# Silu and sigmoid written with tanh in a Mamba layer, and its preparation steps spread over the slots

### What is the reference?

```python
x = x + 0.5 * moe(layernorm(x))          # "FFN a", 8 experts, top 2
x = x + mamba_block(layernorm(x))        # the change is here
x = x + 0.5 * moe(layernorm(x))          # "FFN b"
x = ...                                  # second layer: sorted experts, windowed attention, experts

def mamba_block(x):
    h = layernorm(x) * gamma + beta
    xi, z = split(h @ in_proj_w)                     # 256 channels each
    xi = silu(causal_conv4(xi) + conv_b)
    dt, B, C = split(xi @ x_proj_w)                  # 8, 16, 16
    dt = softplus(dt @ dt_proj_w + dt_proj_b)
    h_t = exp(dt_t * A) * h_{t-1} + dt_t * xi_t * B_t   # scan over 512 steps, 16 states per channel
    y = sum_n(h_t * C_t) + xi * D
    g = gelu((y * silu(z)) @ out_proj_w) @ glu_w + glu_b
    return g[:, :128] * sigmoid(g[:, 128:]) + x
```

### Which lines change?

Silu(z) becomes (tanh(z/2) + 1) * z, which is twice the silu, and the factor of a half goes into the weights behind it: w_out, w_x (a quarter for the columns of B, since u enters the scan twice), D, and the linear half of the gated unit's weights and bias. Sigmoid likewise becomes tanh(G/2) + 1. ScalarE now only writes the tanh; VectorE does the addition and the product, in four new operations of 128x512 per sequence (z2, z3, u0, u1), while the gate of the tail stays one operation. The convolution's bias moves into its first tap. The tanh of u is written into the buffer du. Six small operations of GpSimd and one of VectorE halve the constants once. The slots of the preparation are new: it begins two slots earlier, and the projections with their readers are about two slots apart. The expert stream "a" does two steps instead of one in the two slots 29 and 30.

```diff
--- before.py
+++ after.py
@@ -468,11 +468,12 @@
 
     vec_ld, mat_ld = S.dma("m_vectors_loaded", 5), S.dma("m_weights_loaded", 9)
     zeroed = S.count("m_zeroed", 1, ("ones", "one_r", "b_two", "b_hi", "b_at_lo", "b_lo"))
+    halved = S.count("m_weights_halved", 1, ("w_out", "w_x", "w_b", "w_glu", "b0", "b1"))
     rows_T, a_exp = S.count("m_rows_turned"), S.count("m_a_exp")
-    ready = S.count("m_consts_ready", 1, ("cols", "a"))
-    pd = S.count("m_prep_dve", NSEQ, ("stats", "mv", "h", "c03", "c02", "c01", "c00", "c13", "c12", "c11", "c10", "sp0", "sp1"))
+    ready = S.count("m_consts_ready", 1, ("cols", "half_d", "a"))
+    pd = S.count("m_prep_dve", NSEQ, ("stats", "mv", "h", "z2", "z3", "c03", "c02", "c01", "c00", "c13", "c12", "c11", "c10", "u0", "u1", "sp0", "sp1"))
     pq = S.count("m_prep_pool", NSEQ, ("eps", "eps2", "neg", "rs", "one", "nm", "du0", "du1"))
-    pa = S.count("m_prep_act", NSEQ, ("out", "skip", "e2", "e3", "u0", "u1", "x", "v0", "a0", "x0", "v1", "a1", "x1", "l0", "l1"))
+    pa = S.count("m_prep_act", NSEQ, ("out", "t2", "t3", "skip", "t0", "t1", "x", "v0", "a0", "x0", "v1", "a1", "x1", "l0", "l1"))
     pp = S.count("m_prep_pe", NSEQ, ("T", "in2", "in3", "in0", "in1", "x", "dt0", "dt1"))
     kept = S.dma("m_rows_kept", NSEQ)
     b_ld, c_ld = [S.dma(f"m_b{r}_spread", END) for r in range(RB)], [S.dma(f"m_c{r}_spread", END) for r in range(RB)]
@@ -486,10 +487,12 @@
 
 
 
-    PREP_PE = (13, 15, 16, 17, 20, 24, 25, 26)
-    PREP_ACT = (12, 14, 15, 16, 21, 23, 24, 25, 25, 25, 26, 26, 26, 27, 27)
-    PREP_DVE = (9, 9, 14, 18, 18, 19, 19, 21, 21, 22, 22, 28, 28)
-    PREP_POOL = (10, 28, 28)
+
+
+    PREP_PE = (10, 12, 14, 16, 19, 24, 25, 26)
+    PREP_ACT = (9, 12, 14, 16, 20, 22, 24, 25, 25, 25, 26, 26, 26, 27, 27)
+    PREP_DVE = (7, 7, 11, 13, 15, 17, 17, 17, 18, 20, 20, 20, 21, 22, 23, 28, 28)
+    PREP_POOL = (8, 28, 28)
     TAIL_PE, TAIL_ACT, TAIL_DVE, TAIL_POOL = (5, 6, 8), (5, 6, 8), (1, 1, 7, 9), (2, 2, 10)
     SLOTS = range(-NJ, END + 11)
 
@@ -540,6 +543,16 @@
         eng.wait_ge(zeroed.sem, zeroed.at(0, "ones"))
         eng.tensor_copy(ones[:], ones_f[:]).then_inc(zeroed.sem)
         eng.wait_ge(mat_ld.sem, mat_ld.at(8))
+        eng.tensor_scalar(w_out[:], w_out[:], 0.5, None, ALU.mult).then_inc(halved.sem)
+        eng.tensor_scalar(w_x[:], w_x[:], 0.5, None, ALU.mult).then_inc(halved.sem)
+        eng.wait_ge(halved.sem, halved.at(0, "w_x"))
+        eng.tensor_scalar(w_x[:, :, RANK:RANK + NST], w_x[:, :, RANK:RANK + NST], 0.5, None, ALU.mult).then_inc(halved.sem)
+        eng.tensor_scalar(w_glu[:, 0:D], w_glu[:, 0:D], 0.5, None, ALU.mult).then_inc(halved.sem)
+        eng.wait_ge(halved.sem, halved.at(0, "w_glu"))
+        eng.tensor_scalar(b_glu[0:1, 0:D], b_glu[0:1, 0:D], 0.5, None, ALU.mult).then_inc(halved.sem)
+        eng.wait_ge(halved.sem, halved.at(0, "b0"))
+        eng.tensor_scalar(b_glu[LO:LO + 1, 0:D], b_glu[LO:LO + 1, 0:D], 0.5, None, ALU.mult).then_inc(halved.sem)
+        eng.wait_ge(halved.sem, halved.at(0, "b1"))
         eng.memset(b_two[:].bitcast(F32), 0.0).then_inc(zeroed.sem)
         eng.wait_ge(zeroed.sem, zeroed.at(0, "b_two"))
         eng.tensor_copy(b_two[0:1, :], b_glu[0:1, :]).then_inc(zeroed.sem)
@@ -597,9 +610,11 @@
                 eng.wait_ge(mat_ld.sem, mat_ld.at(8))
             XM.wait(eng)
             eng.matmul(XM.psum[:], w_in[:, c * P:(c + 1) * P], hT[:], start=True, stop=True).then_inc(pp.sem)
-            XM.free = (pa.sem, pa.at(s, f"e{c}")) if c >= NH else (pd.sem, pd.at(s, f"c{c}0"))
-            yield
-        eng.wait_ge(pa.sem, pa.at(s, "u1"))
+            XM.free = (pd.sem, pd.at(s, f"z{c}" if c >= NH else f"c{c}0"))
+            yield
+        if s == 0:
+            eng.wait_ge(halved.sem, halved.at(0, "b1"))
+        eng.wait_ge(pd.sem, pd.at(s, "u1"))
         XM.wait(eng)
         for h in range(NH):
             x = eng.matmul(XM.psum[0:XW, :], w_x[:, h, :], u[q][:, h, :], start=h == 0, stop=h == NH - 1)
@@ -621,6 +636,12 @@
             x = eng.activation(xm[:, k, :], x_at(s)[:, k, :], ACT.Identity, bias=nm[:, 1, k:k + 1], scale=rs[:, 1, k:k + 1])
         x.then_inc(pa.sem)
         yield
+        for h in range(NH):
+            if h == 0 and s >= 2:
+                eng.wait_ge(tq.sem, tq.at(s - 2, "y21"))
+            eng.wait_ge(pp.sem, pp.at(s, f"in{NH + h}"))
+            eng.activation(sz[q][:, h, :], XM.psum[:], ACT.Tanh, scale=0.5).then_inc(pa.sem)
+            yield
         if s >= 2:
             eng.wait_ge(tq.sem, tq.at(s - 2, "fin"))
         for k in range(NT):
@@ -628,16 +649,10 @@
         x.then_inc(pa.sem)
         yield
         for h in range(NH):
-            if h == 0 and s >= 2:
-                eng.wait_ge(tq.sem, tq.at(s - 2, "y21"))
-            eng.wait_ge(pp.sem, pp.at(s, f"in{NH + h}"))
-            eng.activation(sz[q][:, h, :], XM.psum[:], ACT.Silu).then_inc(pa.sem)
-            yield
-        for h in range(NH):
-            if s == 0 and h == 0:
-                eng.wait_ge(ready.sem, ready.at(0, "cols"))
+            if s >= 2 and h == 0:
+                eng.wait_ge(db_done.sem, db_done.at((s - 1) * NJ - 1))
             eng.wait_ge(pd.sem, pd.at(s, f"c{h}0"))
-            eng.activation(u[q][:, h, :], u[q][:, h, :], ACT.Silu, bias=cols[:, CB + h:CB + h + 1]).then_inc(pa.sem)
+            eng.activation(du[q][:, h, :], u[q][:, h, :], ACT.Tanh, scale=0.5).then_inc(pa.sem)
             yield
         if s >= 1:
             eng.wait_ge(kept.sem, kept.at(s - 1))
@@ -645,8 +660,6 @@
         eng.copy(xdb[:], XM.psum[0:XW, :]).then_inc(pa.sem)
         yield
         for h in range(NH):
-            if s >= 2 and h == 0:
-                eng.wait_ge(db_done.sem, db_done.at((s - 1) * NJ - 1))
             eng.wait_ge(pp.sem, pp.at(s, f"dt{h}"))
             eng.activation(dt[q][:, h, :], XM.psum[:], ACT.Identity, bias=cols[:, DB + h:DB + h + 1]).then_inc(pa.sem)
             yield
@@ -674,16 +687,24 @@
         eng.wait_ge(pp.sem, pp.at(s, "T"))
         eng.tensor_scalar(hT[:], XM.psum[:], cols[:, GAM:GAM + 1], cols[:, BET:BET + 1], ALU.mult, ALU.add).then_inc(pd.sem)
         yield
+        for h in range(NH):
+            eng.wait_ge(pa.sem, pa.at(s, f"t{NH + h}"))
+            eng.scalar_tensor_tensor(sz[q][:, h, :], sz[q][:, h, :], 1.0, XM.psum[:], ALU.add, ALU.mult).then_inc(pd.sem)
+            yield
         for h in range(NH):
             for k in reversed(range(TAPS)):
                 back, cv = TAPS - 1 - k, u[q][:, h, :]
                 if back == 0:
                     eng.wait_ge(pp.sem, pp.at(s, f"in{h}"))
-                    eng.tensor_scalar(cv, XM.psum[:], conv_w[:, h, k:k + 1], None, ALU.mult).then_inc(pd.sem)
+                    eng.tensor_scalar(cv, XM.psum[:], conv_w[:, h, k:k + 1], cols[:, CB + h:CB + h + 1], ALU.mult, ALU.add).then_inc(pd.sem)
                 else:
                     eng.wait_ge(pd.sem, pd.at(s, f"c{h}{k + 1}"))
                     eng.scalar_tensor_tensor(cv[:, back:], XM.psum[:, 0:SEQ - back], conv_w[:, h, k:k + 1], cv[:, back:], ALU.mult, ALU.add).then_inc(pd.sem)
                 yield
+        for h in range(NH):
+            eng.wait_ge(pa.sem, pa.at(s, f"t{h}"))
+            eng.scalar_tensor_tensor(u[q][:, h, :], du[q][:, h, :], 1.0, u[q][:, h, :], ALU.add, ALU.mult).then_inc(pd.sem)
+            yield
         for h in range(NH):
             eng.wait_ge(pa.sem, pa.at(s, f"l{h}"))
             eng.scalar_tensor_tensor(dt[q][:, h, :], dt[q][:, h, :], 0.0, du[q][:, h, :], ALU.max, ALU.add).then_inc(pd.sem)
@@ -721,7 +742,7 @@
             if s >= 1 and i == 0:
                 eng.wait_ge(td.sem, td.at(s - 1, "go1"))
             eng.wait_ge(tp.sem, tp.at(s, f"gl{i}"))
-            eng.activation(sg[:, 2 * i:2 * i + 2, :], G[:, :, D:2 * D], ACT.Sigmoid).then_inc(ta.sem)
+            eng.activation(sg[:, 2 * i:2 * i + 2, :], G[:, :, D:2 * D], ACT.Tanh, scale=0.5).then_inc(ta.sem)
             yield
 
     def tail_dve(eng, s):
@@ -734,7 +755,7 @@
             if i == 0:
                 eng.wait_ge(*o_free(s))
             eng.wait_ge(ta.sem, ta.at(s, f"sg{i}"))
-            eng.tensor_tensor(o_at(s)[:, 2 * i:2 * i + 2, :], G[:, :, 0:D], sg[:, 2 * i:2 * i + 2, :], ALU.mult).then_inc(td.sem)
+            eng.scalar_tensor_tensor(o_at(s)[:, 2 * i:2 * i + 2, :], sg[:, 2 * i:2 * i + 2, :], 1.0, G[:, :, 0:D], ALU.add, ALU.mult).then_inc(td.sem)
             yield
 
     def decay(eng, J):
@@ -815,6 +836,8 @@
             if v == -NJ:
                 eng.wait_ge(rows_T.sem, rows_T.at(0))
                 eng.tensor_copy(cols[:], XM.psum[:, 0:8]).then_inc(ready.sem)
+                eng.wait_ge(ready.sem, ready.at(0, "cols"))
+                eng.tensor_scalar(cols[:, DV:DV + NH], cols[:, DV:DV + NH], 0.5, None, ALU.mult).then_inc(ready.sem)
                 eng.wait_ge(a_exp.sem, a_exp.at(0))
                 eng.tensor_scalar(a_neg[:], a_neg[:], -1.0, None, ALU.mult).then_inc(ready.sem)
             if 0 <= v < END:
```

(3 more changed lines are left out.)

### What does the profiler show before the change?

How to read it: one execution, slowest core, us unless ns; L and a number is a source line. 1 busy time by engine, 2 the same in 40 slices (tenths; PEclk the granted TensorE clock), 3 DMA queues, 4 the chain that set the end, 5 groups by cost and what they waited for, 6 DMA issues and landing times. The chain is left out here.

```text
span 1943.0 us, 35709 instructions
## 1 busy us (share of the span) xinstructions
PE 1770.6 (91%) x12117; PEld 1520.2 (78%) x12117; DVE 1223.9 (63%) x2897; ACT 1210.5 (62%) x2022; POOL 1200.7 (62%) x1195
## 2 busy tenths in 40 slices
PE   7999998999989989888789989999699999989998
PEld 6878776777777778766567878888599999978876
DVE  2358876767787677777886446433467666646433
ACT  3567777787687877778775554333477767543442
POOL 3148776776767757778896725465556555534664
PEclk9999998999999999999989989999799999989999
DMA  5023323222223323322231401112454444101113
GB/s 143 1 85 117 98 90 103 90 90 93 90 88 102 103 78 106 91 83 84 83 95 44 134 13 43 38 46 66 145 156 134 120 145 142 40 22 36 46 44 107
DMA packets 120638, 166.95 MB, mean 86 GB/s; under 512 B 13878, under 2 KB 55820, under 8 KB 120460
## 3 DMA queue, kind: packets, MB, share of 16 engines
q1 hardware_dynamic: 112716, 147.74, 25.3%
q0 software_dynamic: 7168, 15.87, 2.7%
q10 hardware_dynamic: 576, 1.05, 0.2%
HBM read 114.28 MB, written 50.33 MB: 85 GB/s over the span
## 5 line engine op out<-in xcount | busy, mean ns | idle before, releaser
L756 POOL TENSOR_TENSOR db<-du_m,bt 128x512 f32<-128x512 f32 x256 | 328.8, 1286 | 170.9 <-DVE bank L761 170.6
L761 DVE TENSOR_TENSOR_SCAN bank<-bank,db 128x512 f32<-128x512 f32 x256 | 312.6, 1221 | 27.2 <-ACT bank L746 27.0
L787 POOL TENSOR_TENSOR y_m<-y_m,ph 128x512 f32<-128x512 f32 x240 | 307.4, 1281 | 0.4 <-DVE ph L776 0.4
L746 ACT ACTIVATE bank<-dt_m,a_neg 128x512 f32<-128x512 f32 x256 | 176.2, 688 | 84.4 <-DVE ph L776 76.1
L776 DVE TENSOR_TENSOR ph<-bank,ct 128x512 f32<-128x512 f32 x240 | 165.9, 691 | 12.4 <-POOL y_m L787 4.4
L1217 POOL TENSOR_TENSOR s_a<-s_a,mx_a 128x768 f32<-128x768 f32 x64 | 94.1, 1470 | 89.1 <-DVE mx_a L1325 89.0
L1356 PE MATMUL bank<-vb_a,pT_a 96*128 96x64 f32 x1024 | 121.9, 272 | 0.2 <-DVE o_a L1367 0.2
L1356 PEld LDWEIGHTS bank<-vb_a,pT_a 96*128 96x128 f32 x1024 | 119.8, 192 | 0.3 <-DVE o_a L1367 0.3
L354 PEld LDWEIGHTS bank<-dn,hf2b 128*128 128x128 f32 x680 | 91.5, 196 | 14.3 <-DVE x_all L413 4.9
L354 PEld LDWEIGHTS bank<-dn,hf0b 128*128 128x128 f32 x688 | 91.5, 194 | 10.4 <-DVE x_all L413 2.8
L354 PEld LDWEIGHTS bank<-dn,hf1b 128*128 128x128 f32 x680 | 92.5, 198 | 8.1
(11 more groups left out here) (453 smaller groups left out, 4952.0 us busy)
## 6 DMA issues: line engine op xcount, KB each, us to landing
bt<-bc_rows SPq DMA_DIRECT2D x128, 256.0 KB, 3.5
ct<-bc_rows SPq DMA_DIRECT2D x128, 256.0 KB, 3.4
sorted<-zero_row SPq DMA_DIRECT2D x64, 288.0 KB, 4.0
k_strips_a<-k_rows SPq DMA_DIRECT2D x32, 256.0 KB, 3.2
q_strips_a<-q_rows SPq DMA_DIRECT2D x32, 256.0 KB, 3.7
q_rows<-q_hi_a SPq DMA_DIRECT2D x16, 256.0 KB, 3.0
q_rows<-q_lo_a SPq DMA_DIRECT2D x16, 256.0 KB, 3.4
vb_a<-v_rows SPq DMA_DIRECT2D x16, 240.0 KB, 3.7
```

The source lines that it names most:

```text
L746: eng.activation(DH[J % 2][:], dt[s % 2][:, j % NH, :], ACT.Exp, scale=a_neg[:, j % NH, j // NH:j // NH + 1]).then_inc(da_done.sem)
L756: eng.tensor_tensor(db[J % RD][:], du[s % 2][:, j % NH, :], bt[N % RB][:], ALU.mult).then_inc(db_done.sem)
L761: eng.tensor_tensor_scan(DH[J % 2][:], DH[J % 2][:], db[J % RD][:], 0.0, ALU.mult, ALU.add).then_inc(hs_done.sem)
L787: eng.tensor_tensor(y[s % 2][:, j % NH, :], y[s % 2][:, j % NH, :], ph[J % RP][:], ALU.add).then_inc(ys_done.sem)
```

### How long did it take before?

| | |
|---|---|
| median of 3 runs | 1942.12 us (1941.42 to 1945.63) |
| the profiled execution | 1944.77 us, span 1943.0 us |
| granted TensorE clock, mean | 0.966 of full speed |
| busy over the span | PE 91%, DVE 63%, ACT 62%, POOL 62% |
| slots of the scan, roughly | 130 us to 1030 us of the span |
| granted clock, 245 to 360 us and 820 to 935 us | 0.93 and 0.94 |
| PE waits for hf0b, hf2b and hf1b, 130 to 1110 us | 11.3, 9.5 and 6.1 us |
| ACT waits for PE (L120) before hf1a and hf0a | 30.1 and 26.4 us |

### What was expected?

TensorE was taken to set the pace where the scan runs, so only its stalls count. Gains of 34 (stalls), 8 (decay) and 3 (clock) less 3 (VectorE) make 42 us, so 1900 us, between 1872 and 1925.

### What happened to the run time?

The kernel needs nearly the same time, 0.49% less.

The median is 1931.13 us (1927.48 to 1938.86, 7 runs) against 1943.75 us for the kernel before in its 7 runs. The ratio on record is 0.9951, with a 95% interval of 0.9932 to 0.9970 (the two medians divided give 0.9935): faster by half a per cent, where two per cent were forecast. The profiled execution took 1927.48 us with a span of 1925.7 us, and its mean granted clock is 0.973 against 0.966.

A forecast was written before the change was run, and what follows sets the result against it.

The forecast's parts named there:

- gains that were counted at 45 us: Three forecast gains before the charge: 34 us of TensorE stalls, 8 us of scan chain, 3 us of granted clock.
- The count of the loads: On ScalarE, 84 table loads of 1.283 us, 108 us, go if tanh lies in the exponential's tables.
- That only TensorE's stalls count, and not ScalarE's own time: In the scan stage TensorE sets the pace, busy 885.9 of 980 us; of ScalarE's 108 us only stalls behind it count.
- That the stalls behind the relu tiles come largely from loads: TensorE's waits for hf0b, hf2b and hf1b (11.3, 9.5, 6.1 us) come largely from table loads ahead of the relu.
- the 51 us of which two thirds were to go: TensorE's waits for relu tiles, sz and convolution; 34 us counted as gain, as some stalls reappear behind other readers.
- The charge of 3 us for four products per sequence: Four VectorE operations in each of 8 sequences, 23 us into an engine with 236 us free, charged at 3 us.
- The length of 0.7 us for each product: Each added VectorE operation was taken as near 0.7 us, 23 us over 8 sequences.
- That two slots of distance remove TensorE's wait of 13.5 us for the convolution: Spacing the preparation by two slots removes TensorE's 13.5 us wait for the convolution, part of the 51 us of waits.
- The return of the granted clock: The granted clock fell to 0.93 and 0.94 in two stretches; its return was counted as 3 us.
- the new pace of the expert stream: The expert stream's changed pace was said to move work and add none; no time was charged.
- The 8 us from a more punctual decay in the last two scans: From 820 to 1030 us, where the scan's own chain is the limit, a more punctual decay may give some 8 us.
- The way to the other side: VectorE products wait for a late tanh, delaying scan and bank release; 23 us land on the path: 1955 us; slower 0.04.

### Why the kernel got faster, but by a quarter of the forecast

The forecast was 1900 us, 42 us less than before, with a range of 1872 to 1925 us. Measured were 1931.13 us and a ratio of 0.9951, some 10 us. The side was right, the size wrong. Of the 32 us that are missing, 17 are the new products on VectorE, charged at 3 us and costing 20, and some 16 are gains that were counted at 45 us and came to 29 (the kernel without the products ran at 0.9849).

**The main cause.** Two things work against each other. The change takes 85 table loads from ScalarE and lays four products per sequence on VectorE. On the new slots, the kernel without those products ran at a ratio of 0.9849, and the kernel with the old silu and sigmoid at 0.9959: the missing loads are worth 0.0110, or 21 us. With the products it ran at 0.9951, so they cost 0.0102, or 20 us. Both figures are uncertain by some 5 us. The rewriting as a whole therefore moved nothing that could be measured, and what stays is the spreading of the slots: alone (with the two earlier steps of the expert stream that go with it), it gave 0.9959 [0.9945, 0.9974], some 8 us.

The traces part the two effects. From the start of the span to the start of the last scan, every kernel has the same matmuls (5527 to 5531 in the records), and TensorE's time there is, in us:

| kernel | stretch | busy | idle |
|---|---|---|---|
| before | 1044.0 | 932.8 | 111.3 |
| tanh forms, old slots | 1055.9 | 938.0 | 117.9 |
| silu and sigmoid, new slots | 1035.3 | 923.5 | 111.8 |
| the whole change | 1031.8 | 917.1 | 114.6 |
| the whole change, u product computed but nothing waits for it | 1023.4 | 923.5 | 99.9 |
| the whole change, no u product | 1015.6 | 919.6 | 95.9 |
| the whole change, no u and no z product | 1012.6 | 919.4 | 93.2 |
| the whole change, second tanh of u through the PSUM bank | 1028.7 | 917.0 | 111.7 |

The spreading left the idle time as it was and shortened the busy time by 9 us. The missing loads took 19 us of idle time away (111.8 to 93.2), and the products put 21 back (93.2 to 114.6). These are single traces: behind this stretch, where the kernels hardly differ, the busy time runs from 833 to 838 us and the idle time from 57.6 to 61.1.

**The count of the loads: right.** 84 loads were to go at silu, at sigmoid and at the exponential, 85 went, of 1.283 us each. The forecast held only if tanh lies in the exponential's tables; the lines with the tanh have no load of their own. The Trainium skill, "ScalarE: Activation LUTs", section "Table sets: the hidden batching unit", lists tanh in the set of exp; the trace agrees.

**That only TensorE's stalls count, and not ScalarE's own time: right.** 109 us of ScalarE came to 21 us, and TensorE's idle time fell by 19.

**That the stalls behind the relu tiles come largely from loads: only in part.** The forecast counted these waits of TensorE (26.9 us) among the 51 us of which two thirds were to go. They were 17.6 us after the change. On the new slots they are 30.1 us with silu and sigmoid and 18.0 us without their loads and without the products. So more than half of them has another cause, which no run here isolates.

**The charge of 3 us for four products per sequence: this step failed.** The forecast put 23 us of work into an engine that had 236 us free in 980, and charged a small part of it. But a free quarter says nothing about the wait for a piece in VectorE's queue. With all four products left out the kernel ran 20 us faster than the whole change. The x projection needs the second u product, and TensorE, which runs in order, stood 18.5 us before it (4.5 us before the change). A kernel that computes the u product and lets nothing wait for it ran at 0.9894, one that leaves it out at 0.9875, the whole change at 0.9951. The hold is thus some 11 of the 15 us that the u product costs, each uncertain by some 5 us. Its place is seen in this stretch of the timeline, after the change: the tanh of the second half on ScalarE, then VectorE (L782 is the scan, L797 the product with C, L706 the new product), then the x projection on TensorE.

```profile
447.01 0.63 ACT L655 ACTIVATE du_m<-u_m 128x512 f32<-128x512 f32 x1
447.92 1.22 DVE L782 TENSOR_TENSOR_SCAN bank<-bank,db 128x512 f32<-128x512 f32 x1
449.18 0.69 DVE L797 TENSOR_TENSOR ph<-bank,ct 128x512 f32<-128x512 f32 x1
449.79 1.27 DVE L706 SCALAR_TENSOR_TENSOR u_m<-du_m,u_m 128x512 f32<-128x512 f32 x1
450.98 1.22 DVE L782 TENSOR_TENSOR_SCAN bank<-bank,db 128x512 f32<-128x512 f32 x1
452.23 0.69 DVE L797 TENSOR_TENSOR ph<-bank,ct 128x512 f32<-128x512 f32 x1
452.84 1.25 DVE L706 SCALAR_TENSOR_TENSOR u_m<-du_m,u_m 128x512 f32<-128x512 f32 x1
454.15 1.91 PE L620 MATMUL bank<-u_m,w_x 128*40 128x512 f32 x4 [1.74 <-DVE u_m L706]
```

VectorE is never idle here. The second tanh is there at 447.64 us. But the second product is one slot, and so a scan and a product with C, behind the first; it ends at 454.09 us, 6.4 us after its tanh, and the x projection begins at 454.15, with 1.74 us of TensorE's idle time before it.

**The length of 0.7 us for each product: too short for half of them.** The two z products took 0.68 us, the two u products 1.25 us (last section).

**That two slots of distance remove TensorE's wait of 13.5 us for the convolution: wrong.** It was 15.5 us after, and 14.8 us with the slots alone. The input projection still waits for four pieces of VectorE through the one shared bank.

**The return of the granted clock, counted as 3 us: mis-sized.** In the scans of sequences 1 to 5 TensorE was busy for 577 us before and for 559 us after with almost the same matmuls, at a granted clock of 0.96 and 0.99. About 18 of the 23 us gained there are a shorter busy time: the clock, and 13 matmuls done earlier. With the new forms on the old slots the clock stayed at 0.96; with the old forms on the new slots it was 0.99. So the new slots and pace bring it. All runs agree: over the whole span the clock was 0.972 to 0.974 with the slots alone, against 0.967 to 0.971 before. In the second of the two stretches that the forecast named, 820 to 935 us, it did not return: it was 0.94 before and 0.91 after.

**What was left out: the start.** The forecast said that the new pace of the expert stream adds nothing. But the earlier preparation comes with two more steps of that stream ahead of the scan. The scan starts 6.3 us later and sequence 0 takes 3.7 us more. The same shift came with the slots alone (7.0 and 5.8 us). How much of it a later step gets back was not isolated.

**The 8 us from a more punctual decay in the last two scans: did not come.** Sequences 6 and 7 took 1.3 us more. Without the products sequence 6 gained 4.7 us. Sequence 7 takes 80.9 us in every kernel, with GpSimd busy for 80.6 of them: there no kernel gained anything by less work on ScalarE or VectorE.

**The way to the other side** was that products on VectorE wait in order and hold up the scan and the bank, at 1955 us. The side is real: with the new forms on the old slots the kernel took 1952.93 us, at a ratio of 1.0085 [1.0068, 1.0102]. The cause named for it is only part of it. Against the kernel before, TensorE has 7 us more idle time there and 5 us more busy time. Against the whole change it has 3 us more idle time and 21 us more busy time, at a granted clock of 0.961 against 0.973 over the span. Over all runs that clock was 0.957 to 0.962 against 0.967 to 0.974. So what the new slots give the tanh forms is mostly clock, as far as single traces show it.

### What carries over to other kernels?

Before moving a function from one engine to another, charge the new piece as a wait and not as work: find who needs its result, in which place of the new engine's queue it stands, and what that engine does in between. Change the form and the schedule in separate kernels; here the new form gave nothing measurable on the new schedule and did harm on the old one, and only the four combinations show it. When pieces share one PSUM bank and an in-order matrix engine, look at the granted clock as well as at the stalls: here it held most of what the new schedule gave.

### What did the runs show of the hardware that was not expected?

**VectorE and GpSimd slow each other over SBUF.** The new product for u, (tanh + 1) * u on 128x512 fp32 with both inputs in SBUF, took 0.68 us in the first sequence, where GpSimd was idle, and 1.25 us in all others, where an instruction of GpSimd ran beside it. In a kernel where the second of the two read its tanh from PSUM, the same operation on the same shape took 0.68 us in every sequence, and the first still 1.27. GpSimd pays too. Beside the VectorE stretch above, its timeline has (L777 is the product with B, L808 the sum)

```profile
449.23 1.29 POOL L777 TENSOR_TENSOR db<-du_m,bt 128x512 f32<-128x512 f32 x1 [1.03 <-DVE bank L782]
450.47 1.73 POOL L808 TENSOR_TENSOR y_m<-y_m,ph 128x512 f32<-128x512 f32 x1
452.28 1.26 POOL L777 TENSOR_TENSOR db<-du_m,bt 128x512 f32<-128x512 f32 x1
453.50 1.72 POOL L808 TENSOR_TENSOR y_m<-y_m,ph 128x512 f32<-128x512 f32 x1
```

with sums of 1.73 us where the group's mean was 1.28 us before. Over the whole kernel that mean is 1.307 us with the products and 1.282 without. The Trainium skill, "SBUF — State Buffer", section "Who interferes with whom", says that a VectorE instruction with two SBUF inputs contends with a GpSimd instruction that reads SBUF, and one with at most one does not. The durations here agree.

**The granted clock differs between two schedules of the same matmuls.** In the scans of sequences 1 to 5 the six kernels on the new slots had 0.99 or 1.00 and the two on the old slots 0.96, whatever engine made the silu. TensorE's idle time in that stretch was 32 to 45 us in the first group, and 50 and 52 us in the second. But the idle time does not decide it alone: the products changed it by 13 us with the clock still at 0.99. And it holds for this stretch only: in sequence 6 the clock was 0.93 before the change and 0.88 to 0.91 in all the others, the one on the old slots too. The new schedule has other distances, an earlier beginning and another pace of the expert stream, and which of them the clock answers to was not tried.
